# Two graph convolutions: the first round gathers rows of x instead of rows of a weighted table

## The chip, the cores and the metric

One core of one Trainium2 chip. The metric is the device time of one execution in microseconds (us), lower is better. The kernel is written by hand for the five engines of the core: TensorE (PE), VectorE (DVE), ScalarE (ACT), GpSimd (POOL) and SyncE (SP), which meet only at semaphores. Every engine works through its own list in order.

## What is computed

12,500 nodes with 128 features, 200,000 edges sorted by destination. Everything is fp32.

```python
def _rgcn_conv(x, src, dst, edge_type, edge_weight, W, root, bias):
    xj = x[src]
    m = zeros
    for r in range(4):
        m = m + (edge_type == r)[:, None] * (xj @ W[r])
    m = m * edge_weight[:, None]
    return segment_sum(m, dst, num_segments=N) + x @ root + bias

ew = (edge_weight - min) / (max - min + 1e-8)
h = relu(layernorm(x))
h = relu(_rgcn_conv(h, src, dst, edge_type, ew, W1, root1, b1))    # round 0
x = x + _rgcn_conv(h, src, dst, edge_type, ew, W2, root2, b2)      # round 1
h = relu(layernorm(x))
x = x + segment_sum(edge_weight[:, None] * h[src], dst) @ W.T + b  # round 2
```

So there are three rounds over all edges. Each fetches a row per edge by its source and adds it, weighted, to the edge's destination.

## The kernel before

**Stage.** Before the first round the kernel builds `table0` in DRAM: for each node the four products `h @ W1[r]`, 512 numbers. For that it loads x in sections of 12 tiles of 128 nodes, takes mean and variance on DVE (`statistics`), normalises on ACT (`normalise`), turns the tile on PE (`turn`), multiplies by W1 and root1 (`wide_and_own`), and stores the result (`table0_out`). In between, the four edge lists (type, source, destination, weight) are loaded, turned into columns, and scaled, and a flag says whether the fast path may be taken (`edge_lists`, `ranges`). The stage also puts `h @ root1 + b1` into `acc`, the sums of all nodes, which stay in SBUF as 128 features by 12,548 nodes.

**Rounds.** 200,000 edges are 1563 chunks of 128. POOL fetches one chunk per indirect DMA (`gather`, L343): 128 rows of 128 numbers, chosen by a column of `idx`. Four chunks make a group, four groups (16 chunks) a unit; there are 391 groups and 98 units, and also 98 tiles of 128 nodes. The rows of four units fit into the ring `rows`. Since the edges are sorted, the destinations of a group lie within a window of 48 nodes: DVE makes a 128x48 matrix per chunk that holds the edge's weight at its node's place (L850 compares, L857 weighs), PE multiplies rows by window and sums over the group (L658), and DVE adds the 48 columns to `acc` at the group's first node, which it reads from a list with `value_load` (L862, L865). In rounds 0 and 1 the code in `idx` is `4*src + type`, so that the table's row already has the right relation's weights in it.

**Finishing a tile.** Two units behind, ACT copies a tile of `acc` out (`prep`, L490), PE multiplies it by W2 (L635) and by root2 and adds x (L638, L640), DVE copies the products to `st` (L811), SP stores them as the next table. The next round's gathers start when the whole table is stored.

**Order.** The lists are written out by hand, the same for each unit: a Python function `unit` per engine, unrolled four times in a hardware loop. Nothing is scheduled by a tool.

Of the kernel before, what the change touches and what calls it, by code (L numbers as in the profile page):

```python
# [11 lines left out]
TS = 12  # L12
SS = 4
TB = 4
SB = TS // TB
# [4 lines left out]
def build(nc, x, src, dst, etype, weight, W1, root1, b1, W2, root2, b2, W3, b3, out):  # L20
# [18 lines left out]
    NS = -(-NT // TS)  # L39
    last_section = NT - (NS - 1) * TS  # L40
    NB = -(-NT // TB)
    CT = -(-C // P)
    MB = -(-CT // 4)
    LISTS = 4 * CT * P

    LIST_LOADS = (CT > 1) + (C - (CT - 1) * P > 1) + 1 + (tail_edges < P)
    assert D == P and RD == 512 and NU == NT and NT % 2 == 0 and last_units == 2 and NI > 4
    assert NG <= 512 and NS == 2 * SS + 1 and TS % TB == 0 and SB % 2 == 1 and MB >= 4
    assert last_section <= TB and ACC - LISTS >= 4 * TB * P

    table = [nc.dram_tensor(f"table{r}", (NT * P, RD if r < 2 else D), fp32, kind="Internal").ap() for r in range(3)]
    gathered = [t.rearrange("n (r d) -> (n r) d", d=D) for t in table]
# [3 lines left out]
    with ctx:  # L56
# [3 lines left out]
        def sem(name):  # L60
# [4 lines left out]
        lists = [acc[:, ACC - LISTS + a * CT * P:ACC - LISTS + (a + 1) * CT * P] for a in range(4)]  # L65

        src_col, code_col = sb("src_col", [P, C], i32), sb("code_col", [P, C], i32)
        key_col, rel = sb("key_col", [P, C]), sb("rel", [P, C])
# [8 lines left out]
        window = sb("window", [P, NSLOT, W])  # L77
        staged = [rows[:, j * TB * R:(j + 1) * TB * R, :].rearrange("p (t r) d -> p t (r d)", r=R) for j in range(SB)]

        x_st = sb("x_st", [P, SS, TS * D])  # L80
        hT4 = sb("hT4", [P, 2, TB * P])
        tile_T = sb("tile_T", [P, 2, P])
        tile_rows = sb("tile_rows", [P, 2, D])
        st = sb("st", [P, 2, RD])
        W1s, W2s = sb("W1s", [P, R, D]), sb("W2s", [P, R, D])
# [7 lines left out]
        iota = sb("iota", [P, P])  # L93
        eps = sb("eps", [P, 1])
        stats = sb("stats", [P, SS * TS, 6])
        mv = sb("mv", [P, SS * TS, 2])
        std, rstd, shift = sb("std", [P, SS * TS]), sb("rstd", [P, SS * TS]), sb("shift", [P, SS * TS])
        ext = sb("ext", [P, 5])
        extg = sb("extg", [P, 5])
# [3 lines left out]

        gwindow = window[:, 0:3, :].rearrange("p s w -> p (s w)")[:, 0:P]
        gtmp = sb("gtmp", [P, 4])

        bank = [ctx.enter_context(nc.psum_tensor(f"bank{k}", [P, 512], fp32)) for k in range(8)]
        own0_ps, turn_ps, wide_ps = bank[0:2], bank[2:4], bank[4:8]
        list_ps, base_ps, w3_ps = bank[4:8], bank[4], bank[5]
        agg_ps, fin_ps, own_ps = bank[0:4], bank[4:6], bank[6:8]  # L110

        s_list = [sem(f"s_list{k}") for k in range(4)]
        s_lists_go = sem("s_lists_go")
        s_weights = sem("s_weights")
        s_const = sem("s_const")
        s_cast = sem("s_cast")
# [3 lines left out]
        s_ext, s_extg = sem("s_ext"), sem("s_extg")  # L121
        s_flag = sem("s_flag")
        s_w3, s_w3c = sem("s_w3"), sem("s_w3c")
        s_step = sem("s_step")
        s_hold = sem("s_hold")

        s_x = [sem(f"s_x{k}") for k in range(SS)]
        s_stats, s_mv, s_std, s_rstd, s_shift = (
            sem(n) for n in ("s_stats", "s_mv", "s_std", "s_rstd", "s_shift"))
        s_norm = sem("s_norm")  # L130
        s_turn, s_hT = sem("s_turn"), sem("s_hT")
        s_wide, s_wide_d, s_wide_a = sem("s_wide"), sem("s_wide_d"), sem("s_wide_a")
        s_own0, s_own0_sb = sem("s_own0"), sem("s_own0_sb")
        s_table0 = [sem(f"s_table0_{k}") for k in range(SB)]

# [3 lines left out]

        s_prep, s_fin, s_fin_a, s_fin_d = (sem(n) for n in ("s_prep", "s_fin", "s_fin_a", "s_fin_d"))  # L140
        s_own, s_own_sb, s_zero = sem("s_own"), sem("s_own_sb"), sem("s_zero")
        s_load = [sem("s_load0"), sem("s_load1")]
        s_stored = [sem("s_stored0"), sem("s_stored1")]

        s_gidx, s_grow = sem("s_gidx"), sem("s_grow")
# [808 lines left out]
```

## Time and profile before

| | us |
|---|---|
| median of three runs (6095.79 to 6098.52) | 6098.4 |
| the profiled execution | 6097.32 |
| its span, first to last instruction | 6095.5 |
| POOL: from the start to the first gather | 185.35 |
| gathers of round 0, start of the first to start of round 1's first | 185.35 to 2155.64 |

The profile names each engine's busy time and, per line of the kernel, the count, the mean of one instruction in ns, and what ended the idle time in front of it. In a timeline row the first number is the start, the second the duration of the merged instructions.
### The profile page before, as it was taken

The page shows a single profiled execution, that of the slowest core. Times are in us where ns is not written, and L with a number is a line of the kernel's source. Part 1 is how long each engine was busy: PE and PEld are TensorE (multiplying, and loading weights), DVE is VectorE, ACT ScalarE, POOL GpSimd, SP SyncE. Part 2 cuts the span into 40 slices and gives each one's busy share as a digit, 9 for nine tenths or more (in the row PEclk, how much of TensorE's full clock was granted, in tenths as well). Part 3 has the DMA queues.
Part 4 walks back from the last instruction along what each step waited for, and adds up shares of the span by engine and source line. Part 5 has one row for each costly group of instructions (what it writes and reads, how often), then busy time and mean ns, then how long its engine had stood idle before and what let it go on. Part 6 is the DMA issues. An engine that isn't in the chain of part 4 may idle for free.

```text
span 6095.5 us, 44939 instructions
## 1 busy us (share of the span) xinstructions
PE 3463.2 (57%) x10661; PEld 2568.6 (42%) x10661; DVE 1105.8 (18%) x3166; ACT 276.2 (5%) x778; POOL 4450.1 (73%) x4709
## 2 busy tenths in 40 slices
PE   6666665666666655555555555554555555555555
PEld 3444444444444434444444444443444444444444
DVE  5211111111111111211212112111111111111111
ACT  4100000000000000000000000000000000000000
POOL 0577777777777767777777777777777777777777
PEclk9655555555555555555555555555555555555555
DMA  6322222222222222222222222222222222222222
GB/s 189 95 69 68 70 68 70 70 68 70 70 68 70 67 57 59 60 59 59 58 60 59 59 59 59 59 59 54 59 59 59 58 59 59 59 59 59 59 59 57
DMA packets 268429, 401.86 MB, mean 66 GB/s; under 512 B 85488, under 2 KB 168277, under 8 KB 268389
## 3 DMA queue, kind: packets, MB, share of 16 engines
q0 software_dynamic: 150048, 307.60, 20.0%
q1 hardware_dynamic: 110182, 89.89, 4.5%
q10 hardware_dynamic: 8158, 3.92, 0.3%
q8 instruction: 15, 0.25, 0.0%
q14 instruction: 26, 0.20, 0.0%
HBM read 330.44 MB, written 70.63 MB: 66 GB/s over the span
## 4 chain that ended last, share of the span: by engine, by line
POOL 72%; issue 24%; PE 2%; ACT 1%; DVE 0%; ACTq 0%; POOLq 0%; DMA 0%; DVEq 0%; SPq 0%
POOL rows L343 72%; PE bank L567 1%; ACT x_st L424 0%; PE bank L570 0%; ACTq L394 0%; PE bank L554 0%; POOLq L177 0%; DMA rows<-table,idx 0%; POOLq L360 0%; PE bank L635 0%; PE bank L591 0%; ACT acc L443 0%; POOLq L156 0%; ACTq L409 0%; DMA table<-rows 0%
## 5 line engine op out<-in xcount | busy, mean ns | idle before, releaser
L343 POOL DMA_INDIRECT rows<-table,idx x4689 | 4442.3, 947 | 1575.2 <-issue 1443.4
L658 PE MATMUL bank<-window,rows 128*128 128x48 f32 x9378 | 3008.5, 424 | 2571.8 <-DMA rows<-table,idx 2564.2
L658 PEld LDWEIGHTS bank<-window,rows 128*128 128x128 f32 x9378 | 2313.4, 309 | 3296.4 <-DMA rows<-table,idx 3185.5
L865 DVE TENSOR_TENSOR acc<-acc,bank 128x48 f32 x1173 | 239.0, 204 | 4864.6 <-PE bank L658 4625.1
L850 DVE TENSOR_TENSOR window<-iota,rel 128x768 f32<-128x768 f32 (+1 forms) x294 | 279.3, 950 | 0.0
L635 PE MATMUL bank<-W2s,tile_T 128*128 128x512 f32 x196 | 199.9, 1124 | 0.7 <-ACT tile_T L490 0.7
L857 DVE TENSOR_TENSOR window<-window,sw_col 128x768 f32<-128x768 f32 x196 | 187.6, 957 | 1.0
L490 ACT ACTIVATE tile_T<-acc 128x128 f32 (+1 forms) x294 | 89.7, 306 | 2148.9 <-DVE acc L865 2148.9
L497 ACT ACTIVATE acc<-bank,b2s 128x128 f32 (+1 forms) x98 | 36.0, 367 | 1744.5 <-PE bank L640 1744.5
L500 ACT ACTIVATE std<-mv,eps 128x1 f32<-128x1 f32 x98 | 28.8, 294 | 1777.1 <-DVE mv L817 1777.0
L638 PEld LDWEIGHTS bank<-tile_T,root2s 128*128 128x128 f32 x196 | 66.1, 337 | 101.3 <-issue 100.8
L567 PE MATMUL bank<-W1s,hT 128*128 128x512 f32 x196 | 92.7, 617 | 9.4 <-ACT hT L432 9.4
L857 DVE TENSOR_TENSOR window<-window,w_col 128x768 f32<-128x768 f32 x98 | 93.6, 955 | 0.1
L644 PE MATMUL bank<-W3T,tile_T 128*128 128x128 f32 x196 | 74.2, 484 | 2.4 <-ACT tile_T L490 2.4
L811 DVE COPY st<-bank 128x512 f32<-128x512 f32 x98 | 67.2, 686 | 4.3 <-PE bank L635 4.3
L638 PE MATMUL bank<-tile_T,root2s 128*128 128x128 f32 x196 | 62.2, 421 | 0.0
L640 PE MATMUL bank<-ident,tile_rows 128*128 128x128 f32 x196 | 61.8, 419 | 0.0
L725 DVE COPY rows<-bank 128x512 f32<-128x512 f32 x74 | 50.8, 690 | 48.4 <-PE bank L567 46.3
L846 DVE COPY idx<-code_col 128x16 int32 (+1 forms) x196 | 58.5, 301 | 0.9 <-issue 0.9
L567 PEld LDWEIGHTS bank<-W1s,hT 128*128 128x128 f32 x196 | 36.8, 198 | 47.9 <-issue 37.2
L644 PEld LDWEIGHTS bank<-W3T,tile_T 128*128 128x128 f32 x196 | 53.4, 333 | 2.7 <-ACT tile_T L490 2.7
L635 PEld LDWEIGHTS bank<-W2s,tile_T 128*128 128x128 f32 x196 | 53.5, 333 | 1.0 <-ACT tile_T L490 1.0
(82 smaller groups left out, 591.4 us busy)
## 6 DMA issues: line engine op xcount, KB each, us to landing
rows<-table,idx POOLq DMA_INDIRECT x4689, 2.5
table<-st SPq DMA_DIRECT2D x98, 256.0 KB, 2.4
table<-rows SPq DMA_DIRECT2D x24, 1024.0 KB, 4.5
table<-st SPq DMA_DIRECT2D x98, 64.0 KB, 1.7
x<-st SPq DMA_DIRECT2D x98, 64.0 KB, 1.6
tile_rows<-x SPq DMA_DIRECT2D x98, 64.0 KB, 2.1
tile_rows<-in_x_dram SPq DMA_DIRECT2D x97, 64.0 KB, 2.8
out_dram<-st SPq DMA_DIRECT2D x97, 64.0 KB, 2.1
```

Source lines behind the costliest of these rows:

```text
L343: eng.indirect_dma_start(out=rows[:, slot, :], out_offset=None, in_=gathered[r][:, :], in_offset=bass.IndirectOffsetOnAxis(ap=idx[:, slot: ...
L490: eng.activation(tile_T[:, s, :], columns(t), ACT.Relu if r == 0 else ACT.Copy).then_inc(s_prep, 1)
L567: eng.matmul(wide_ps[t][:, :], hT4[:, par, t * P:(t + 1) * P], W1s[:, :, :].rearrange("p r d -> p (r d)"), start=True, stop=True).then_inc ...
L635: eng.matmul(fin_ps[s][:, :], tile_T[:, s, :], W2s[:, :, :].rearrange("p r d -> p (r d)"), start=True, stop=True).then_inc(s_fin, 1)
L638: eng.matmul(own_ps[s][:, 0:P], root2s[:, :], tile_T[:, s, :], start=True, stop=False)
L640: eng.matmul(own_ps[s][:, 0:P], tile_rows[:, s, :], ident[:, :], start=False, stop=True).then_inc(s_own, 1)
L644: eng.matmul(fin_ps[s][:, 0:D], tile_T[:, s, :], W3T[:, :], start=True, stop=True).then_inc(s_fin, 1)
L658: ins = eng.matmul(agg_ps[v][:, q * W:(q + 1) * W], rows[:, slot, :], window[:, slot, :], start=(k == 0), stop=(k == n - 1))
L811: eng.tensor_copy(st[:, s, :], fin_ps[s][:, :]).then_inc(s_fin_d, 1)
L850: eng.tensor_tensor(window[:, v * UC:v * UC + n, :], iota[:, 0:W].unsqueeze(1).to_broadcast([P, n, W]), rel[:, bass.ds(c, n)].unsqueeze(2) ...
L857: eng.tensor_tensor(slots, slots, wt[:, bass.ds(c, n)].unsqueeze(2).to_broadcast([P, n, W]), ALU.mult).then_inc(s_window, 1)
L865: eng.tensor_tensor(a, a, agg_ps[v][:, q * W:(q + 1) * W], ALU.add).then_inc(s_acc, 1)
```

## The change

The table, its stage, the sections of x and their buffers are gone. Round 0 gathers rows of x itself, by source alone. What the stage did once per node is now done once per edge or per unit:

- DVE takes mean and variance of the four gathered chunks of a group (`mean_and_var`) and, in the first group of a unit, of one tile of x too; ACT takes the root and normalises the rows in place (`normalise`).
- The window is 192 wide: 48 nodes for each of the four relations. DVE makes it with one `tensor_scalar` per chunk (L890). PE multiplies rows by it into four half-unit banks (L632).
- ACT copies the sums of a half unit to SBUF (`sums_out`, L435), PE multiplies the four relations' parts by `W1[k]` and adds them up (`mix_unit`, L572), and DVE adds the result to `acc` (`adds`).
- The tile's own part, `h @ root1`, is made in the unit too: PE turns the normalised tile (L578), ACT copies it (L403), PE multiplies (L584), DVE adds (L831). `acc` is cleared at the start by ACT.
- A finished tile of round 0 is now handled one unit later, and ACT instead of DVE copies the 512 products out (L418).
- The first 64 gathers no longer wait for any list or flag: their indices come from a load of the first 128x128 sources, turned on PE. The casts of the lists leave POOL for ACT and DVE, and the maximum over partitions is taken with PE and DVE instead of POOL.

Rounds 1 and 2 keep their code. The core of the diff. On ACT:

```diff
+            def first_round():
+
+                def sums_out(u, v, h, w):
+                    eng.wait_ge(s_half, u * 2 + (h + 1))
+                    wait(eng, s_mix, u - 1)
+                    eng.activation(sums[:, v % 2, 2 * h:2 * h + w, :].rearrange("p g w -> p (g w)"),
+                                   half_ps[v % 2 * 2 + h][:, 0:w * RW], ACT.Copy).then_inc(s_sums, 1)
...
                 def unit(i, v):
+                    u = i * RING + v
...
+                    for q in range(UG):
+                        n = group_chunks(u, q) if q in groups_of(u) else 0
+                        g, p = u * UG + q, q % 2
+                        if n:
+                            root_of_var(g, p, n + (q == 0))
+                        if q == 0 and not first(u, 3):
+                            finish0(u - 3, (v - 3) % 2, i * 2 + (v - 3) // 2)
+                        if q < 2 and not first(u, 1):
+                            sums_out(u - 1, v - 1, q, 2)
+                        if q == 2:
+                            own_turned(u, v % 2)
+                        if n:
+                            eng.wait_ge(s_shift, g + 1)
+                            for k in range(n):
+                                slot = rows[:, v * UC + q * CG + k, :]
+                                ins = normalise(slot, slot, p, k)
+                            if q == 0:
+                                ins = normalise(h_rows[:, v % 2, :], x_rows[:, v, :], p, n)
+                            ins.then_inc(s_norm, 1)
+                        if q == UG - 1 and not first(u, 2):
+                            eng.wait_ge(s_acc, u * UG)
+                            eng.wait_ge(s_own0_add, u - 1)
+                            prep(0, u - 2, v % 2)
...
+            def finish0(t, s, n):
+
+                eng.wait_ge(s_fin, t + 1)
+                wait(eng, s_stored[s], n * 16)
+                eng.activation(st[:, s, :], wide_ps[:, :], ACT.Copy).then_inc(s_fin_a, 1)
+                eng.wait_ge(s_own, t + 1)
+                hold(eng)
+                eng.activation(columns(t), own_ps, ACT.Identity, bias=b2s[:, 0:1]).then_inc(s_own_sb, 1)
```

On PE:

```diff
+                    for q in range(UG):
+                        h = q // 2
+                        if q in groups_of(u):
...
+                            eng.wait_ge(s_norm, g + 1)
+                            for k in range(n):
+                                ins = eng.matmul(half_ps[v % 2 * 2 + h][:, q % 2 * RW:(q % 2 + 1) * RW], rows[:, v * UC + q * CG + k, :],
+                                                 wide[:, v % 2, q * CG + k, :], start=(k == 0), stop=(k == n - 1))
+                            if q % 2 == 1 or q == groups_of(u)[-1]:
+                                ins.then_inc(s_half, 1)
+                        if q == 1:
+                            own_turn(u, v % 2)
+                            if not first(u, 1):
+                                mix_unit(u - 1, v - 1, UG)
+                    own0(u, v % 2)
+                    if not first(u, 2):
+                        finish0(u - 2, v % 2, (v - 2) % XR)
```

On DVE:

```diff
+                            mean_and_var(g, p, sources)
...
+                            for k in range(n):
+                                c = u * UC + (q * CG + k)
+                                ins = eng.tensor_scalar(wide[:, v % 2, q * CG + k, :], iota[:, 0:RW], key0[:, bass.ds(c, 1)],
+                                                        sw_col[:, bass.ds(c, 1)], ALU.is_equal, ALU.mult)
+                            scale_and_shift(g, p, n + (q == 0))
+                        if q == 1 and not first(u, 1) and (not isinstance(u, int) or u + RING - 1 < NU):
+
+                            eng.wait_ge(s_half, u * 2)
+                            take_idx(src_col, u * UC + (RING - 1) * UC, (v - 1) % RING, chunks_of(u + RING - 1))
+                        if q == 2 and not first(u, 1):
+                            adds(u - 1, v - 1, UG)
+                        if q == 3 and not first(u, 1):
+                            eng.wait_ge(s_acc, u * UG)
+                            add_own0(u - 1)
```

**ScalarE, one unit in the loop of round 0.** In this order list, and in those below, a row is one instruction or a run of equal ones, with the semaphores it waits for. Before:

```order
L497 ISA [waits s_own]
L497 ACTIVATE acc<-bank,b2s 128x128
L513 ISA
L490 ISA [waits s_acc,s_fin]
L490 ACTIVATE tile_T<-acc 128x128
```

After, from the first group of a unit into its second:

```order
L393 ACTIVATE std<-mv,eps 128x5 [waits s_mv]
L153 ISA [waits s_fin]
L418 ACTIVATE st<-bank 128x512 [waits s_stored0]
L421 ACTIVATE acc<-bank,b2s 128x128 [waits s_own]
L433 ISA
L435 ACTIVATE sums<-bank 128x384 [waits s_mix,s_half]
L397 ACTIVATE rows<-rows,shift,rstd 128x128 [waits s_shift]
L397 ACTIVATE rows<-rows,shift,rstd 128x128 x3
L397 ACTIVATE h_rows<-x_rows,shift,rstd 128x128
L392 REGISTER_ALU
L393 ACTIVATE std<-mv,eps 128x4 [waits s_mv]
```

Two instructions per unit have become some thirty, and the copy of an earlier tile (L418, which waits for `s_fin` of PE) stands in front of the normalising of the unit's first rows and of the root of its second group.

**TensorE, the end of a unit and the start of the next, round 0.** Before, behind the sixteenth chunk:

```order
L152 REGISTER_ALU [waits s_prep]
L635 MATMUL bank<-W2s,tile_T 128x512 [waits s_fin_d]
L638 MATMUL bank<-tile_T,root2s 128x128 [waits s_own_sb]
L639 ISA
L640 MATMUL bank<-ident,tile_rows 128x128 [waits s_load0]
```

After, from the last group of a unit:

```order
L632 MATMUL bank<-win,rows 128x192 [waits s_norm,s_wide]
L632 MATMUL bank<-win,rows 128x192 x3
L582 REGISTER_ALU
L584 MATMUL bank<-hT,root1s 128x128 [waits s_own0_add,s_hT]
L590 MATMUL bank<-W2s,tile_T 128x512 [waits s_fin_a,s_prep]
L593 MATMUL bank<-tile_T,root2s 128x128 [waits s_own_sb]
L594 MATMUL bank<-ident,x_rows 128x128
```

The tile's product by W2, whose `s_fin` ACT waits for above, stands behind the last group's chunks, which wait for ACT's normalising (`s_norm`).

**VectorE, the adds and the last group of a unit, round 0.** Before, between two adds stood the work for the unit four ahead:

```order
L865 ISA [waits s_acc]
L865 TENSOR_TENSOR acc<-acc,bank 128x48
L846 ISA
L846 COPY idx<-code_col 128x16
L862 ISA
L862 TENSOR_LOAD base_i
L862 ISA x2
```

After, an add, then the last group:

```order
L822 ISA [waits s_own0_add,s_mix]
L822 TENSOR_LOAD base_i
L822 ISA x2
L825 ISA [waits s_acc]
L825 TENSOR_TENSOR acc<-acc,bank 128x48
...
L804 BN_STATS stats<-rows 128x6 [waits s_row31,s_row30,s_row28,s_row29]
L804 BN_STATS stats<-rows 128x6 x3
L806 REGISTER_ALU
L809 BN_AGGR mv<-stats 128x2 [waits s_stats]
L809 BN_AGGR mv<-stats 128x2 x3
```

The four adds of a unit now stand in a row, wait for `s_mix` of PE, and the statistics of the last group stand behind them.

## Rows read from the trace of the kernel before

**Rows 1.** The page: busy time of the engines, and the granted clock in 40 slices.

```profile
PE 3463.2 (57%) x10661; PEld 2568.6 (42%) x10661; DVE 1105.8 (18%) x3166; ACT 276.2 (5%) x778; POOL 4450.1 (73%) x4709
PEclk9655555555555555555555555555555555555555
```

**Rows 2.** The page: the chain that ended last, share of the span by engine.

```profile
POOL 72%; issue 24%; PE 2%; ACT 1%; DVE 0%; ACTq 0%; POOLq 0%; DMA 0%; DVEq 0%; SPq 0%
```

**Rows 3.** Groups by line: busy us, mean ns, idle before and its releasers.

```profile
L343 POOL DMA_INDIRECT rows<-table,idx x4689 | 4442.3, 947 | 1575.2 <-issue 1443.4 <-DMA table<-rows 118.2 <-DMA x<-st 13.5
...
L440 ACT ACTIVATE rows<-bank 128x512 f32<-128x512 f32 x24 | 14.2, 592 | 39.5 <-PE bank L567 39.5
...
L779 DVE TENSOR_SCALAR sw_col<-w_col,extg,wscale 128x1563 f32<-128x1563 f32 x1 | 1.1, 1093 | 0.0
```

**Rows 4.** Timeline of POOL up to the first gather: start us, us, idle before.

```profile
12.02 0.28 POOL L321 TENSOR_SCALAR_AFFINE_SELECT ident<-ident 128x128 f32<-128x128 f32 x1 [10.62 <-issue]
...
66.75 0.40 POOL L337 PARTITION_ALL_REDUCE extg<-ext  x1 [45.07 <-DVEq L768]
185.35 1.29 POOL L343 DMA_INDIRECT rows<-table,idx  x1 [118.20 <-DMA table<-rows]
```

**Rows 5.** Timeline of POOL where round 0 goes over to round 1.

```profile
2139.42 0.94 POOL L343 DMA_INDIRECT rows<-table,idx  x1 [0.30 <-issue]
2155.64 1.58 POOL L343 DMA_INDIRECT rows<-table,idx  x1 [15.28 <-issue]
```

**Rows 6.** Timeline of the stage: the edge lists on PE, statistics on DVE, normalising on ACT.

```profile
6.11 2.42 DVE L700 BATCH_NORM_STATS2 stats<-x_st 128x6 f32<-128x128 f32 x12 [5.96 <-DMA x_st<-in_x_dram]
8.67 0.90 DVE L706 BATCH_NORM_AGGREGATE mv<-stats 128x2 f32<-128x6 f32 x12
...
38.55 4.71 ACT L424 ACTIVATE x_st<-x_st,shift,rstd 128x128 f32<-128x128 f32 x12
...
44.32 3.30 PE L591 MATMUL bank<-ident,acc 128*128 128x128 f32 x26 [1.76 <-issue]
...
170.34 0.87 ACT L424 ACTIVATE x_st<-x_st,shift,rstd 128x128 f32<-128x128 f32 x2
```

**Rows 7.** Timeline of TensorE's loads at the low clock, 512 columns each.

```profile
72.38 0.33 PEld L567 LDWEIGHTS bank<-W1s,hT 128*128 128x128 f32 x1 [0.52 <-DVE rows L725]
73.23 0.33 PEld L567 LDWEIGHTS bank<-W1s,hT 128*128 128x128 f32 x1 [0.52 <-issue]
```

**Rows 8.** Timeline of PE and ACT at the end of a unit in round 0.

```profile
2128.81 2.04 PE L635 MATMUL bank<-W2s,tile_T 128*128 128x512 f32 x2
...
2131.82 0.37 ACT L497 ACTIVATE acc<-bank,b2s 128x128 f32<-128x128 f32 x1 [19.15 <-PE bank L640]
```

**Rows 9.** Timeline of ACT in round 1: the root, and the normalising that follows from it.

```profile
4104.35 0.29 ACT L500 ACTIVATE std<-mv,eps 128x1 f32<-128x1 f32 x1 [19.03 <-DVE mv L817]
4105.08 0.46 ACT L503 ACTIVATE st<-bank,shift,rstd 128x128 f32<-128x128 f32 x1 [0.43 <-DVE shift L825]
```

**Rows 10.** Timeline of DVE in round 0: adds and index copies.

```profile
1010.32 0.20 DVE L865 TENSOR_TENSOR acc<-acc,bank 128x48 f32 x1 [16.05 <-PE bank L658]
1010.47 0.17 DVE L846 COPY idx<-code_col 128x16 int32 x1
1011.32 0.20 DVE L865 TENSOR_TENSOR acc<-acc,bank 128x48 f32 x1 [0.68 <-issue]
...
1030.51 0.41 DVE L846 COPY idx<-code_col 128x16 int32 x1
...
2130.53 0.21 DVE L865 TENSOR_TENSOR acc<-acc,bank 128x48 f32 x1 [0.54 <-DVE acc L865]
```

**Rows 11.** Timeline of PE: a burst in the stage, with the idle time before it.

```profile
71.36 5.90 PE L567 MATMUL bank<-W1s,hT 128*128 128x512 f32 x8 [9.39 <-ACT hT L432]
```

**Rows 12.** Stretches of 1 us: their length, busy PE, PEld, DVE, ACT, POOL, then PEclk.

```profile
65.00:66.00 1.00, 0.00 (x0) 0.00 (x0) 1.00 (x1) 0.00 (x0) 0.00 (x0) 0.79 0.00 0
75.00:76.00 1.00, 1.00 (x3) 0.48 (x2) 0.69 (x1) 0.00 (x0) 0.00 (x0) 0.59 1.03 264
```

More of the change, by code:

```diff
@@ L11 @@
 W = 48
[L12 to L15, printed above, removed]
+XR = 4
 LN_EPS = 1e-5
@@ L160, in first, with units @@
             return isinstance(b, int) and b < n
-        def sections(eng, step):
-            for b in range(SS):
-                step(b, b, TS)
-            with eng.Fori(1, 2) as i:
-                for s in range(SS):
-                    step(i * SS + s, s, TS)
-            step(NS - 1, (NS - 1) % SS, last_section)
-        def units(eng, unit):
+        def units(eng, unit, whole=True):
             def body(i, n):
@@ L188, in tiles, with fours @@
                     tile(i * 2 + v, v, i)
+        def fours(eng, tile):
+            for v in range(XR):
+                tile(v, v, 0)
+            with eng.Fori(1, NT // XR) as i:
+                for v in range(XR):
+                    tile(i * XR + v, v, i)
+            for v in range(NT % XR):
+                tile(NT // XR * XR + v, v, NT // XR)
         def groups_of(u):
@@ L253, in _ @@
[L253 to L271 removed]
+            first_edges = src[0:P * P].rearrange("(p e) -> p e", e=P)
@@ L356, in fast @@
             def fast(r):
-                def unit(i, v):
-                    u = i * RING + v
-                    eng.wait_ge(s_idx, u + (r * NU + 1))
-                    hold(eng)
-                    for k in range(chunks_of(u)):
-                        gather(r, v * UC + k, s_row[v * UC + k])
                 table_ready(r)
-                units(eng, unit)
+                units(eng, lambda i, v: gather_unit(r, i, v), whole=r > 0)
             def general(r):
@@ L509, in unit @@
                     u = i * RING + v
-                    if not first(u, 2):
-                        finish(r, u - 2, v % 2, i * 2 + (v - 2) // 2)
+                    if r == 1 and not first(u, 2):
+                        finish1(u - 2, v % 2, i * 2 + (v - 2) // 2, NG)
                     if not first(u, 1):
@@ L787, in step @@
-            def step(b, s, n):
-                statistics(b, s, n)
-                if not first(b, 2):
-                    batch_out(b - 2, SB - 1, TB)
-                scale_and_shift(b, s, n)
-                if not first(b, 1):
-                    for j in range(SB - 1):
-                        batch_out(b - 1, j, TB)
-                if first(b, 2) and b == 1:
-                    edge_lists()
-                if isinstance(b, int) and b == NS - 1:
-                    ranges()
-            sections(eng, step)
@@ L921, in _ @@
+                (fours if r == 0 else tiles)(eng, tile)
             with eng.If(narrow == 1):
-                for r in range(3):
-                    fast(r)
+                first_round()
+                fast(1)
+                fast(2)
             with eng.Else():
```

893 lines of the change are left out of this document (467 added, 426 removed).

## The prediction

> **What bounds the kernel now.** I read the page first. POOL is busy 4450.1 us, more than any other engine, and does little but gathers [rows 1]; the chain that ended last lies on POOL for 72% and on its issue for 24% [rows 2]. So the views that count are the group of the gathers and POOL's timeline. A gather takes 0.947 us and the next starts 0.30 us later: 1.25 us per chunk, 20.0 us per unit of 16, whatever the others do [rows 3, 5]. Round 0's first gather starts at 185.35 us and its last at 2139.42; round 1 starts at 2155.64, 16.2 us later, when the last tiles are finished and stored [rows 4, 5]. TensorE waits for rows and mostly has its low clock, 0.5 in 38 of 40 slices [rows 1]. The stage before the first gather, 185 us, is all that the gathers don't cover, and the change goes for it. To be weighed is what it puts into round 0.
>
> **What goes.** The first 64 gathers need only the identity matrix, a turned 128x128 and a copy of indices. The identity is made at 12.02 us on POOL [rows 4], so I put the first gather at 14.3, with bounds of 13 and 18. If gathers alone set round 0, it would start 171 us earlier. The processing of rows still waits for the flag: turning the lists began at 44.32 and the maxima were there at 66.75, so 22.4 us [rows 4, 6]. In the changed kernel this can start once lists are loaded and cast, for which I take 20 us (bounds 12.3 and 30); scaling of the weights (1.09 us, rows 3), the three-relation key, the maximum by way of PE and some fifteen tiny instructions add about 9. Processing starts at 52 us (bounds 45 and 62). The 64 gathers last until 94, and the first new indices come at about 72, so POOL doesn't pause there.
>
> **What comes, by engine.** Against 20.0 us per unit:
> - ACT: normalising. Twelve rows take 4.71 us and two take 0.87, so 0.384 each further row; four take 1.64, five 2.02 [rows 6]. Seventeen per unit with four roots of 0.29 [rows 9], a 512-wide copy of 0.59 [rows 3], two of 384, and three small ones: 10.5 us.
> - PE: at the low clock a 512-wide instruction takes 0.85 [rows 7], so by columns 192 take 0.32 and 128 take 0.21; two instructions per product. Sixteen chunks 10.2, four mixes 2.6, the turned tile and root1 0.9, W2, root2 and x 2.6: 16.3 us low, half of that high. The array's load (0.33) hides behind 512 columns in rows 7; if it did not hide behind 192, PE would need over 20.
> - DVE: twelve statistics 2.42 and twelve aggregations 0.90 [rows 6], so 1.4 for a group with its gap; four windows of 192. Such a window costs between 0.13 (192/1563 of 1.093, rows 3) and 0.30 (that and a small instruction's 0.17, rows 10); I take 0.2, since instructions in a run overlap. Reciprocal and shift 0.44 (4104.64 to 4105.08, rows 9). That is 2.6 per group (2.3 to 3.1), 10.6 per unit, plus four adds, an index copy and the tile's add: about 15.5.
>
> So no engine is full. If only sums counted, round 0 would stay bound by the gathers.
>
> **The circle.** They don't, because the engines wait for each other in a ring, and each list is in order. Follow one unit from the moment t when DVE has the shift of its last group:
> 1. ACT normalises the group: 1.7 with the handoff.
> 2. PE, whose list has W2 behind this group: handoff and first load 0.3, eight instructions 2.55, root1 0.43, W2 2.04 [rows 7, 8]. `s_fin` at t + 7.0. PE has idled some 5 us before this (steps 5 and 6), so I give it the low clock: PE had nothing to do from 61.97 to 71.36 [rows 11], and between 65 and 66 its clock fell (0.79, rows 12).
> 3. ACT waits for exactly that in front of the next unit's first rows. From W2's end (2130.85) to the update of `acc` 0.97 [rows 8], the update 0.37, `sums_out` 0.45 (between 0.3 and the 0.59 of rows 3), five rows 2.02, then root to normalising 0.73 [rows 9], four rows 1.64: the second group is normalised at `s_fin` + 6.2.
> 4. PE: the first group's chunks from +3.9. Low clock: 2.75, then 2.55 for the second group, 0.43 for the turn, 2.55 for the mix, 0.2 to drain: mixed at `s_fin` + 12.4. High clock all through: +9.3, waiting for ACT. Rising on the way: the burst of rows 11 began at 71.36, and at 75 to 76 the clock rose (0.59, rows 12), 4.5 us in; so here at +8.4, and the mix ends at +10.5.
> 5. DVE waits for the mix, then makes four adds in a row. An add costs 0.75 (idle 0.54 and 0.21) to 1.00 (1010.32 to 1011.32) [rows 10]. In the kernel before, idle reading hid beside window work; here nothing lies between. 3.5 (3.0 to 4.0).
> 6. The last group stands behind them: 2.6. Then t again.
>
> Sum: 1.7 + 5.3 + 10.5 + 3.5 + 2.6 = **23.6 us per unit**; with the high clock from `s_fin` on 22.4, with the low clock throughout 25.5. Between step 2's burst and step 4's lie 3 us of idle PE, less than the idle time after which it fell in rows 12, so units in which it rose in the first burst may keep it: I take two units of 23.6 to one of 22.4, 23.2. That is above 20.0, so POOL idles in round 0, about 3 us per unit.
>
> **Sum.** Start 52; the first three units, which finish no tile, 12 + 17 + 18 = 47; 95 x 23.2 = 2204; the drain 18 (16.2 before [rows 5]; now sums, mix and adds lie in it too). Round 1's first gather at 2321 instead of 2155.64: +165. Rounds 1 and 2 keep code and pace. The profiled execution took 6097.32 us, 1.8 over its span and 1.1 under the median; 6097.3 + 165 = **6263 us**, 2.7% slower. It breaks even where 52 + 47 + 95 T + 18 = 2155.6, T = 21.5 us.
>
> **Rivals.**
> - *Faster: the gathers stay the bound.* If the ring takes no more than 20.0 us, round 0 is 14.3 + 1955 (185.35 to 2139.42 and one gather) + 22 of drain = 1991, and the time 6097.3 - 164 = 5933. Its place is step 2: with the high clock there 2.8 instead of 5.3, the ring is 1.7 + 2.8 + 9.3 + 3.5 + 2.6 = 19.9. For it: such a state keeps itself up, since rows then come in groups each 5 us, and PE's idle gaps are shorter than the one in which the clock fell [rows 11, 12]. Against it: processing starts with 64 rows queued and PE idle 5 us in each unit, and the ring has no slack to catch up. Under 21.5 it is faster at all. 0.21.
> - *Low clock throughout.* 25.5 per unit: 52 + 47 + 2422 + 18 = 2539, +383, 6481. For it: PE has 0.5 now almost always [rows 1]. Against: bursts of 5 to 8 us come in each unit, and such a burst raised it [rows 11, 12]. 0.09.
> - *POOL and DVE hold each other up.* An index copy took 0.17 in one place and 0.41 in another, where a gather was under way [rows 10]; the gathers beside stayed at 0.947 on the mean [rows 3]. There is one such copy per unit now, and there will be 16 windows from one SBUF operand besides. If DVE pays 0.24 for each, only step 6's four count: +1.0 on T, 6358. If POOL pays a window's 0.26 per gather, a gather is 1.51 and the round 14.3 + 2360 + 22 = 2396, +241, 6338, even where the ring is short. Chance 0.08. The Trainium skill ("SBUF — State Buffer", Who interferes with whom) says that copies and `tensor_scalar` in a 2-port mode take a port pair shared with GpSimd as an exclusive lock, and that whoever comes second waits for the whole instruction; rows 10 agree for DVE as the one that waits, and no row here shows POOL as that one for a copy.
> - *A short ring that still binds*, each step at its short end, T = 20.5 to 21.9: 6007 to 6140. 0.12, half of it faster.
>
> **How the numbers follow.** Forecast 0.50 (T from 21.9 to 24.7, 6140 to 6405), the rivals as given. This kernel's measurement can tell 0.2%, 12 us, from no change; that is 0.13 us of T. Faster: 0.21 and half of 0.12, 0.27. Same: 0.04. Slower: 0.69. For 8 in 10 the range must hold the gather-bound case and most of the low-clock one: 5925 to 6450. The forecast's own range is 6140 to 6405.
>
> **What would show it.** First gather near 14 us. In round 0, POOL idle before the first gather of a unit, by about 3 us, released by DVE's index copy and its busy share near 0.65 rather than 0.75. ACT's copy L418 with a wait of several us for PE L590; DVE's L825 waiting for PE L572; PEclk between 0.6 and 0.8 in round 0 and 0.5 after. Round 1's first gather near 2320. It is wrong if POOL keeps 1.25 us in round 0 (the ring closes in 20), if a window takes over 0.4, or if PE's 192 columns don't hide the load of 128 (a chunk then 1.07 instead of 0.64).

## The result, and the profile after

The changed kernel took 6215.95 us (median of 4 runs, 6209.53 to 6230.38), the kernel before 6097.23 (6095.79 to 6098.52): a ratio of 1.0198, with a 95% interval of 1.018 to 1.0216. It is 119 us slower. The forecast was 6263, with its own range from 6140 to 6405. The profiled execution took 6216.04 us, with a span of 6214.1. Ratios below are all to the kernel before on the same chip; differences between two changed kernels are taken from their ratios, times 6097.

From the page of the changed kernel: busy time (answers to [rows 1]), three rows of the span in 40 slices, and the chain that ended last ([rows 2]).

```profile
PE 3413.4 (55%) x11399; PEld 2722.7 (44%) x11399; DVE 1935.0 (31%) x8362; ACT 1124.7 (18%) x3047; POOL 4451.5 (72%) x4697
...
DVE  6555555555555531122211222111111111111111
...
POOL 7766666666666637777777777776777777777776
PEclk7887777777777765555555555555555555555555
...
POOL 47%; issue 20%; PE 17%; ACT 6%; DVE 5%; DVEq 4%; ACTq 1%; POOLq 0%; DMA 0%; SPq 0%
```

POOL has the same work as before (4451.5 against 4450.1 us), but in the first 14 slices, which are round 0, its share is mostly down to 6 from 7, and no other engine is near full. The chain went from POOL 72% to 47%, and PE, ACT and DVE, which had 3% together, now have 28%. No single engine took POOL's place; the chain changes engines many times.

Groups by line on the changed kernel: busy us, mean ns, idle before and its releaser. The first two answer to [rows 3], L343.

```profile
L304 POOL DMA_INDIRECT rows<-table,idx x3126 | 2961.0, 947 | 1044.1 <-issue 1030.5
...
L304 POOL DMA_INDIRECT rows<-in_x_dram,idx x1563 | 1488.4, 952 | 705.7 <-issue 451.6
L632 PE MATMUL bank<-win,rows 128*128 128x192 f32 x3126 | 885.6, 453 | 960.1 <-ACT rows L397 667.0
...
L890 DVE TENSOR_SCALAR win<-iota,key,sw_col 128x192 f32<-128x192 f32 x1563 | 506.5, 384 | 4.7 <-issue 4.5
```

A gather costs what it did. What grew is POOL's idle time in round 0, and the waits say for whom. Waits of the changed kernel: us in total, times, longest.

```profile
DVE acc L825 <- PE bank L572: 353.3, 98, 5.3
ACT st L418 <- PE bank L590: 339.5, 98, 4.9
...
POOL rows L304 <- DVE idx L858: 251.7, 85, 3.8
```

The first two are the two waits of the circle, once per unit each, 3.6 and 3.5 us on the mean. The third is POOL's price: in 85 units it waits for new indices. One such place, and both ends of round 0, on POOL's timeline (they answer to [rows 4, 5]):

```profile
1.21 0.28 POOL L296 TENSOR_SCALAR_AFFINE_SELECT ident<-ident 128x128 f32<-128x128 f32 x1 [0.25 <-POOL ident L294]
...
5.26 1.10 POOL L304 DMA_INDIRECT rows<-in_x_dram,idx  x1 [2.35 <-DVE idx L727]
...
1200.70 0.94 POOL L304 DMA_INDIRECT rows<-in_x_dram,idx  x1 [3.29 <-DVE idx L858]
...
2196.01 0.94 POOL L304 DMA_INDIRECT rows<-in_x_dram,idx  x1 [0.30 <-issue]
2275.39 0.94 POOL L304 DMA_INDIRECT rows<-table,idx  x1 [78.44 <-issue]
```

Round 0's first gather is 180.1 us earlier than before, and round 1's is 119.7 later (2275.39 against 2155.64). That is the whole difference of the two times: rounds 1 and 2 take as long as they did, to 1.2 us.

One turn of the circle on the changed kernel, first on PE, then on ACT, then on DVE (t is 1211.82, the end of DVE's shift, L817).

```profile
1213.64 2.90 PE L632 MATMUL bank<-win,rows 128*128 128x192 f32 x8 [6.07 <-ACT rows L397]
1216.33 0.64 PE L584 MATMUL bank<-hT,root1s 128*128 128x128 f32 x2
1216.76 1.09 PE L590 MATMUL bank<-W2s,tile_T 128*128 128x512 f32 x2
...
1221.31 5.46 PE L632 MATMUL bank<-win,rows 128*128 128x192 f32 x16 [3.02 <-ACT h_rows L397]
1226.56 0.42 PE L578 MATMUL bank<-ident,h_rows 128*128 128x128 f32 x1
1226.77 1.65 PE L572 MATMUL bank<-sums,W1s 128*128 128x192 f32 x8
```

```profile
1211.85 1.65 ACT L397 ACTIVATE rows<-rows,shift,rstd 128x128 f32<-128x128 f32 x4 [1.12 <-DVE shift L817]
...
1216.81 0.30 ACT L393 ACTIVATE std<-mv,eps 128x5 f32<-128x5 f32 x1 [3.03 <-DVE mv L809]
1217.98 0.60 ACT L418 ACTIVATE st<-bank 128x512 f32<-128x512 f32 x1 [0.86 <-PE bank L590]
1218.50 0.37 ACT L421 ACTIVATE acc<-bank,b2s 128x128 f32 x1
1218.77 0.48 ACT L435 ACTIVATE sums<-bank 128x384 f32<-128x384 f32 x1
1219.14 1.64 ACT L397 ACTIVATE rows<-rows,shift,rstd 128x128 f32<-128x128 f32 x4
```

```profile
1206.21 0.20 DVE L825 TENSOR_TENSOR acc<-acc,bank 128x48 f32 x1 [3.34 <-PE bank L572]
1207.05 0.20 DVE L825 TENSOR_TENSOR acc<-acc,bank 128x48 f32 x1 [0.63 <-DVE acc L825]
...
1208.71 0.20 DVE L825 TENSOR_TENSOR acc<-acc,bank 128x48 f32 x1 [0.63 <-DVE acc L825]
1208.99 0.87 DVE L804 BATCH_NORM_STATS2 stats<-rows 128x6 f32<-128x128 f32 x4
1210.01 0.38 DVE L809 BATCH_NORM_AGGREGATE mv<-stats 128x2 f32<-128x6 f32 x4
1210.31 1.22 DVE L890 TENSOR_SCALAR win<-iota,key,sw_col 128x192 f32<-128x192 f32 x4
1211.44 0.17 DVE L815 RECIPROCAL rstd<-std 128x4 f32<-128x4 f32 x1
1211.65 0.17 DVE L817 SCALAR_TENSOR_TENSOR shift<-mv,rstd 128x4 f32<-128x4 f32 x1
```

Read them as a ring. DVE has the last group's shift; ACT normalises; PE works behind it and comes to W2 (L590); ACT, which holds the next rows, first waits for W2 (L418); then it normalises, PE takes up after 3.02 us of idle time, and its mix (L572) ends; DVE, which stands at its adds (L825), makes four of them, and only then the statistics of the group that started all this. While one engine is in the ring the others mostly stand.

### The profile page after: what moved, and what is told of

Its sections match the earlier page's. It is cut to its first block, busy times and chain, and to the rows that moved or that the text cites. A ratio compares the mean times of both kernels' runs of the same rounds, so it can differ in the third digit from the quotient of the medians.

```text
span 6214.1 us, 58678 instructions
## 1 busy us (share of the span) xinstructions
PE 3413.4 (55%) x11399; PEld 2722.7 (44%) x11399; DVE 1935.0 (31%) x8362; ACT 1124.7 (18%) x3047; POOL 4451.5 (72%) x4697
## 4 chain that ended last, share of the span: by engine, by line
POOL 47%; issue 20%; PE 17%; ACT 6%; DVE 5%; DVEq 4%; ACTq 1%; POOLq 0%; DMA 0%; SPq 0%
POOL rows L304 47%; PE bank L632 11%; ACT rows L397 5%; DVEq L822 3%; PE bank L572 2%; PE bank L590 2%; DVE win L890 2%; DVE stats L804 1%; PE bank L584 1%; ACT h_rows L397 1%; DVE mv L809 1%; DVE acc L825 1%; ACT st L418 0%; DVE shift L817 0%; DVEq L825 0%
## 5 line engine op out<-in xcount | busy, mean ns | idle before, releaser
L304 POOL DMA_INDIRECT rows<-table,idx x3126 | 2961.0, 947 | 1044.1 <-issue 1030.5
L660 PE MATMUL bank<-win,rows 128*128 128x48 f32 x6252 | 2062.9, 430 | 1789.6 <-DMA rows<-table,idx 1784.5
L660 PEld LDWEIGHTS bank<-win,rows 128*128 128x128 f32 x6252 | 1565.2, 311 | 2311.9 <-DMA rows<-table,idx 2211.9
L304 POOL DMA_INDIRECT rows<-in_x_dram,idx x1563 | 1488.4, 952 | 705.7 <-issue 451.6
L632 PE MATMUL bank<-win,rows 128*128 128x192 f32 x3126 | 885.6, 453 | 960.1 <-ACT rows L397 667.0
L825 DVE TENSOR_TENSOR acc<-acc,bank 128x48 f32 x1173 | 240.2, 205 | 3757.4 <-PE bank L660 3095.7
L632 PEld LDWEIGHTS bank<-win,rows 128*128 128x128 f32 x3126 | 766.2, 273 | 1044.3 <-issue 1044.0
L397 ACT ACTIVATE rows<-rows,shift,rstd 128x128 f32<-128x128 f32 x1563 | 641.6, 483 | 123.2 <-DVE shift L817 116.1
L890 DVE TENSOR_SCALAR win<-iota,key,sw_col 128x192 f32<-128x192 f32 x1563 | 506.5, 384 | 4.7 <-issue 4.5
L804 DVE BATCH_NORM_STATS2 stats<-rows 128x6 f32<-128x128 f32 x1563 | 341.0, 281 | 96.1 <-issue 66.3
L809 DVE BATCH_NORM_AGGREGATE mv<-stats 128x2 f32<-128x6 f32 x1759 | 172.9, 158 | 72.4 <-DVE stats L804 20.7
L913 DVE TENSOR_TENSOR win<-iota,rel 128x768 f32<-128x768 f32 x196 | 186.2, 950 | 0.0
L572 PE MATMUL bank<-sums,W1s 128*128 128x192 f32 (+1 forms) x784 | 152.4, 340 | 0.0
L590 PE MATMUL bank<-W2s,tile_T 128*128 128x512 f32 x196 | 148.1, 849 | 3.7 <-ACT tile_T L410 3.7
L572 PEld LDWEIGHTS bank<-sums,W1s 128*128 128x128 f32 x784 | 137.5, 208 | 4.4
L418 ACT ACTIVATE st<-bank 128x512 f32<-128x512 f32 x98 | 58.5, 597 | 339.5 <-PE bank L590 339.5
L435 ACT ACTIVATE sums<-bank 128x384 f32<-128x384 f32 x196 | 93.6, 478 | 0.0
```

The costliest lines, as they stand in the source:

```text
L304: eng.indirect_dma_start(out=rows[:, slot, :], out_offset=None, in_=gathered[r][:, :], in_offset=bass.IndirectOffsetOnAxis(ap=idx[:, slot: ...
L397: return eng.activation(out_rows, in_rows, ACT.Relu, bias=shift[:, p, k:k + 1], scale=rstd[:, p, k:k + 1])
L572: ins = eng.matmul(mix_ps[:, 0:w], W1s[:, k, :], rhs(k), start=(k == 0), stop=(k == R - 1))
L590: eng.matmul(wide_ps[:, :], tile_T[:, s, :], W2s[:, :, :].rearrange("p r d -> p (r d)"), start=True, stop=True).then_inc(s_fin, 1)
L632: ins = eng.matmul(half_ps[v % 2 * 2 + h][:, q % 2 * RW:(q % 2 + 1) * RW], rows[:, v * UC + q * CG + k, :], wide[:, v % 2, q * CG + k, :], ...
L660: ins = eng.matmul(agg_ps[v][:, q * W:(q + 1) * W], rows[:, slot, :], window[:, slot, :], start=(k == 0), stop=(k == n - 1))
```

## The experiments

The theory (ring): in round 0 each unit takes as long as that ring, TensorE's clock included, and no engine's load. Rivals: VectorE's load with its sixteen windows; VectorE and the gathers holding each other up; a clock that is a passenger; ScalarE's load.

**1. Take W2's result later (fin_later).** In ScalarE's unit:

```diff
-                        if q == 0 and not first(u, 3):
-                            finish0(u - 3, (v - 3) % 2, i * 2 + (v - 3) // 2)
                         if q < 2 and not first(u, 1):
                             sums_out(u - 1, v - 1, q, 2)
...
                             ins.then_inc(s_norm, 1)
+                        if q == 1 and not first(u, 3):
+                            finish0(u - 3, (v - 3) % 2, i * 2 + (v - 3) // 2)
```

> ScalarE takes the 512-wide result of W2 (and waits for it) after it has normalised the next unit's second group, not before the first. Theory (a ring of waits sets round 0): the 6.2 us from W2's end to the second group leave the ring, normalising (done at t + 8) runs beside TensorE's W2 (t + 6.3), and the ring is t + 7.0, two groups, turn and mix 8.1 low or 4 to 6 high or rising, adds 3.3, last group 2.85: 17 to 19.5 us, under the gathers' 20.0. Round 1's first gather at 5.3 + 1563 x 1.25 + 30 = 1990 instead of 2275, the time 5930; with the low clock throughout the ring is 21.3 and the time about 6080. Rival load (VectorE's windows and statistics, or VectorE and the gathers holding each other up): nothing of that changes, so 6216 within 15.

Measured: 5929.65 us, ratio 0.9727 (0.9711 to 0.9743). Round 0's gathers in the stretch from 300 to 1900 us; the columns are busy us, mean ns, idle before, first of this kernel:

```profile
L304 POOL DMA_INDIRECT rows<-in_x_dram,idx x1281 | 1211.5, 946 | 390.4 <-issue 390.4
```

and of the changed kernel:

```profile
L304 POOL DMA_INDIRECT rows<-in_x_dram,idx x1123 | 1067.1, 950 | 534.2 <-issue 322.7 <-DVE idx L858 211.5
```

1600 us over 1281 gathers is 1.249 us each, the gathers' own pace, and the wait for DVE's indices is gone. In the same 1600 us 158 more gathers are made, and the statistics, windows and matmuls of 158 more chunks beside them, so neither VectorE's load nor a contention set the pace. Round 1's first gather came at 1990.14 us (1990 expected). TensorE's clock is higher here too, 0.82 on the mean against 0.75 (the columns are those of experiment 7):

```profile
300.00:1900.00 1600.00, 911.19 (x3928) 771.68 (x3929) 1001.81 (x5152) 810.66 (x2170) 1209.93 (x1281) 0.82 0.25 69
```

That alone doesn't explain the gain: in experiment 7 a clock of 0.85 with the ring closed gives 65 us, not 287.

**2. Add later (adds_later).** In VectorE's unit, behind the last group's statistics and windows:

```diff
-                        if q == 2 and not first(u, 1):
+                        if q == 3 and not first(u, 1):
                             adds(u - 1, v - 1, UG)
```

> VectorE makes the four adds of the unit before after its last group, not ahead of it. Theory (ring): the last group's 2.85 us and its normalising 1.7 leave the ring; it is now mix, adds 3.3, the tile's preparation 0.7, root1 and W2 2.5, then 10.5 (9.3 to 12.4) from W2's end to the mix: 17.3 us (16.1 to 19.2), under the gathers' 20.0; the time 5930 (to 5960), round 1's first gather near 1990. Rival load or contention: same instructions on every engine, so 6216 within 15. Rival 'TensorE's clock alone': unchanged too.

Measured: 5931.56 us, ratio 0.973 (0.9713 to 0.9746), round 1 at 1994.83. Opening the ring at another place, on another engine, gives the same.

**3. and 4. The same work inside and outside the ring (copy_in, copy_off).**

In copy_in the two copies stand behind the wait for W2; copy_off has the same two lines ahead of `finish0`.

```diff
                         if q == 0 and not first(u, 3):
                             finish0(u - 3, (v - 3) % 2, i * 2 + (v - 3) // 2)
+                            for k in range(2):
+                                eng.activation(key_col[:, k * RD:(k + 1) * RD], W2s[:, :, :].rearrange("p r d -> p (r d)"), ACT.Copy)
```

> Two more 512-wide copies (0.59 us each, to a buffer that nothing reads) on ScalarE in each unit from the fourth on, just behind the copy of W2's result, where the ring passes. Theory (ring): all of it shows, 2 x 0.59 x 95 = +112 us over the changed kernel, 6328 (6315 to 6345). Rival ScalarE's load is not the bound and there is no ring through it (VectorE's load or contention sets the unit): +0 to +20.

> The same two copies on ScalarE, but ahead of its wait for W2's result instead of behind it. ScalarE has nothing to do there from about t + 2.6 to t + 6.3. Theory (ring): 0 (up to +10) against the changed kernel, 6216 to 6226. Rival (ScalarE's load sets the unit): +112 as with the copies behind the wait.

Measured: copy_in 6322.1 us, 1.037 (1.0353 to 1.0387), 105 us more than the changed kernel (112 expected); a unit takes 23.89 us on the mean of 95 against 22.74, 1.15 more, and the two copies last 1.14. copy_off 6197.62 us, 1.0157 (1.014 to 1.0174): no cost, even 25 us less. The same two instructions in the two places, on ScalarE's timeline of copy_in:

```profile
1229.63 0.60 ACT L418 ACTIVATE st<-bank 128x512 f32<-128x512 f32 x1 [3.83 <-PE bank L592]
...
1230.42 1.14 ACT L448 ACTIVATE key_col<-W2s 128x512 f32<-128x512 f32 x2
```

and of copy_off, where they fill idle time that was there:

```profile
1244.61 1.13 ACT L447 ACTIVATE key_col<-W2s 128x512 f32<-128x512 f32 x2
1248.82 0.60 ACT L418 ACTIVATE st<-bank 128x512 f32<-128x512 f32 x1 [3.08 <-PE bank L592]
```

In 78 of the 95 units with copies ScalarE still waits for W2 behind them, 0.5 to 3.6 us. In the other 17, where VectorE comes late (last section), the copies end 0.3 to 0.6 us behind W2's end.

**5. and 6. Windows inside and outside the ring (win_q3, win_q1).**

These two kernels leave out a part of the sums; in win_q1 the condition is `q == 1`.

```diff
-                            for k in range(n):
-                                c = u * UC + (q * CG + k)
...
+                            if q == 3 and not isinstance(u, int):
+                                eng.sem_inc(s_wide)
+                            else:
+                                for k in range(n):
+                                    c = u * UC + (q * CG + k)
...
+                                ins.then_inc(s_wide, 1)
                             scale_and_shift(g, p, n + (q == 0))
```

> The changed kernel without the four weighted windows of each unit's last group (from the fifth unit on; TensorE multiplies by what stood there, so this part of the sums is left out). That group's windows lie in the ring, behind the adds. Theory (ring): 4 x 0.33 = 1.3 us less per unit, x 94 = -122 us against the changed kernel (-105 to -135), near 6094. Rival (VectorE and the gathers hold each other up on a shared port, or VectorE's load): the same, but then the twin, without the second group's windows, gains as much.

> The twin: the changed kernel without the four windows of each unit's second group (same part left out, same count). There VectorE waits for ScalarE's root until t + 9.4 in any case, with its windows long done. Theory (ring): 0 (-20 to +20, the spread that TensorE's clock gives this kernel), 6216. Rival load or contention: as much as the last group's, about -122.

Measured: win_q3 6162.79 us, 1.0087 (1.007 to 1.0104), 68 us under the changed kernel where 122 were expected; win_q1 6180.13 us, 1.0114 (1.0092 to 1.0137), 51 under it where none was expected. Neither theory had these numbers. VectorE's timeline of win_q3 shows why the first is half of what I gave it:

```profile
1203.16 0.87 DVE L804 BATCH_NORM_STATS2 stats<-rows 128x6 f32<-128x128 f32 x4
1204.19 0.38 DVE L809 BATCH_NORM_AGGREGATE mv<-stats 128x2 f32<-128x6 f32 x4 [0.15 <-DVE stats L804]
1204.93 0.18 DVE L815 RECIPROCAL rstd<-std 128x4 f32<-128x4 f32 x1 [0.37 <-ACT std L393]
```

Without windows the group takes 2.15 us from its statistics to the shift's end (1203.16 to 1205.15 and 0.16), with them 2.83 (1208.99 to 1211.65 and 0.17); over 93 units the means are 2.19 and 2.86. The windows had covered ScalarE's root; now VectorE waits 0.37 for it. They were worth 0.67 and not 1.3: times 94, 63 us.

For win_q1 the expectation of 0 was missed. The windows were not on the path: the shift of the second group starts 3.83 us after W2's end with them and 3.84 without, on ScalarE's root. What got shorter is TensorE's stretch from W2's end to the end of the mix, 9.53 us on the mean against 9.82. The single values of the unit are those of the changed kernel (23.2, 23.6, 22.2, 23.1, 21.5, 23.0, 21.1 us in turns), but 31 of its 95 units are under 22 us against 14 in the changed kernel, and 22 in copy_off. These kernels move between a few patterns of TensorE's clock, and in what share of the units each comes has changed. The four runs of win_q1 alone lie between 6165 and 6194 us. So on this ring a difference of up to 50 us with no instruction in the ring changed isn't a cost, and the total of win_q3 can't confirm the 0.67 by itself; the group's duration does. What picks the pattern stays open.

**7. and 8. Keep TensorE busy in its waits (pe_fill, pe_fill_more).** The products go to a PSUM bank that the next unit overwrites.

pe_fill_more makes four instead of three of them here, and two more behind PE's `finish0`.

```diff
+                        if q == 2 and not first(u, 1):
+                            for _ in range(3):
+                                eng.matmul(half_ps[(v + 1) % 2 * 2][:, :], root1s[:, :],
+                                           W2s[:, :, :].rearrange("p r d -> p (r d)"), start=True, stop=True)
                         if q == 1:
                             own_turn(u, v % 2)
```

> The changed kernel with three more 512-wide products per unit on TensorE behind the third group (root1 by W2, to a PSUM bank that the next unit overwrites), where it waits 7 to 8 us for the adds and the last group. They take 2.5 us at the high clock, 5.1 at the low. Theory (ring, the clock being part of it): the granted clock in round 0 rises from 0.75 to over 0.9 and the ring goes from 22.7 towards its high-clock value, 4.5 to W2's end, 9.3, 3.3 and 2.85: 20.0 us (to 21.2): 5935 to 6070, 5990 taken. Rival (the clock is no part of it: the wait chain is of fixed handoffs and other engines): 6216 or up to 100 more, TensorE having more to do.

> The changed kernel with four more 512-wide products per unit on TensorE behind the third group and two more behind W2 and root2, so that both of its waits (7 to 8 us for the adds, 3 us for ScalarE) are filled for the larger part at the high clock. With three products in one of the waits only, the clock went from 0.75 to 0.84 and units of 21.1 us alternated with units of 23.0 to 23.4, in which it fell on the way. Theory (ring with the clock in it): granted clock over 0.95 in round 0, every unit at most 21.1, and with W2 at the high clock too (t + 4.4 instead of t + 6) 19.5, so the gathers bind: 5935, up to 6010 if W2's burst stays low. Rival (the clock is a passenger, and the fill only gained by chance): no further gain on 6150, or a loss of up to 150 by TensorE's longer list.

Measured: pe_fill 6162.3 us, 1.0091 (1.0074 to 1.0107), 65 less than the changed kernel but not the 226 that I took, and outside the range of 5935 to 6070: the clock rose only to 0.85. pe_fill_more 6000.64 us, 0.9844 (0.9827 to 0.986), 216 less, inside its range. The stretch from 300 to 1900 us: its length, busy PE, PEld, DVE, ACT, POOL, then PEclk, first of the changed kernel,

```profile
300.00:1900.00 1600.00, 908.09 (x3429) 793.09 (x3428) 876.89 (x4490) 702.76 (x1890) 1066.13 (x1123) 0.75 0.23 61
```

then of pe_fill,

```profile
300.00:1900.00 1600.00, 1049.73 (x3960) 816.32 (x3960) 899.77 (x4614) 723.85 (x1947) 1095.53 (x1153) 0.85 0.23 63
```

and of pe_fill_more:

```profile
300.00:1900.00 1600.00, 1175.46 (x4761) 819.05 (x4759) 976.54 (x4992) 780.92 (x2106) 1194.55 (x1257) 0.96 0.25 68
```

TensorE has more to do each time and round 0 gets shorter. A unit of pe_fill_more at the high clock from W2 to the mix, on PE:

```profile
1213.44 1.54 PE L632 MATMUL bank<-win,rows 128*128 128x192 f32 x8 [2.81 <-ACT rows L397]
...
1215.04 1.02 PE L590 MATMUL bank<-W2s,tile_T 128*128 128x512 f32 x2
...
1216.34 1.88 PE L648 MATMUL bank<-W2s,root1s 128*128 128x512 f32 x4
1219.56 1.54 PE L632 MATMUL bank<-win,rows 128*128 128x192 f32 x8 [1.33 <-ACT h_rows L397]
```

Eight instructions of 192 columns take 1.54 us where they took 2.90, and such units take 19.5 to 19.8 us, the 19.9 that the prediction gave its faster rival. They alternate with units of 21.0 to 21.6, in which W2's burst still starts low, so the mean is 20.50. The clock is part of the ring: from 22.74 to 20.50 us, 2.2 us of each unit. They come off where TensorE works: the way to W2's end takes 5.25 us on the mean instead of 6.44, from there to the end of the mix 8.72 instead of 9.82, and the adds and the last group what they took.

**9. What the early start is worth (late_gather).** On top of fin_later, POOL waits for the flag ahead of its first 64 gathers:

```diff
+            eng.wait_ge(s_flag, 1)
+            narrow = eng.value_load(flag[0:1, 0:1], min_val=0, max_val=1)
...
             for v in range(RING):
                 gather_unit(0, 0, v)
...
-            eng.wait_ge(s_flag, 1)
-            narrow = eng.value_load(flag[0:1, 0:1], min_val=0, max_val=1)
```

> The kernel with ScalarE's copy of W2's result moved behind the second group (the gathers are its bound), and POOL waiting for the flag before the first gather instead of after the first 64. This separates what the early first gather is worth. Theory: where gathers set the round each us of start shows: first gather at 48.5 instead of 5.3, +43 us, 5973 (5968 to 5978). Rival (the start is covered by the processing that can't begin before 49 anyway): 0 to +20, since only the 20 us in which the first unit is gathered show.

Measured: 5979.36 us, 0.9792 (0.9776 to 0.9808), 40 us over fin_later by the ratios. First gather at 48.25 instead of 5.28, round 1 at 2031.92, 41.8 later. Once the gathers set the round, the start shows nearly in full.

**10. Both moves (both_later).** The edits of experiments 1 and 2 together.

> Both moves together: ScalarE takes W2's result behind the second group, VectorE makes the adds behind the last. Either move alone gives 5930, bound by the gathers at 1.25 us. Theory: the ring is shorter still, but it no longer sets anything: 5930 (5925 to 5940), round 1's first gather near 1990. Rival (each move removed a part of what still limits, round 0 isn't at the gathers' own pace): up to 30 us less.

Measured: 5932.08 us, 0.9731 (0.9715 to 0.9747), round 1 at 1991.82. Nothing is added to either move alone: the ring is out of it. The version to keep is fin_later, 2.7% faster than the kernel before and 4.6% than the changed one (5929.65 over 6215.95).

## Why the prediction was right

The forecast was the likeliest case, and its mechanism is the one that the runs show: opening the ring at either of two places (experiments 1 and 2) gives the gathers' own pace. The size came out in part by luck, since errors inside the unit cancelled. By its own sum:

- *Start.* Predicted 52 and 47 for three units, 99. Statistics began at 49.28, and the third unit was done at 97.28.
- *The drain.* Predicted 18. From the end of the last unit, a short one (2257.20), to round 1's first gather (2275.39) it is 18.2.
- *Per unit.* Predicted 23.2, measured (2257.20 - 97.28) / 95 = 22.74. 95 x 0.46 is 44 us of the 46 by which the forecast was too high for round 1 (2321 against 2275). This is the mis-sized term.
- *Inside it.* The steps in us, from t, the end of the last group's shift; measured are the mean and range of 93 units:

| | predicted | measured |
|---|---|---|
| t to W2's end | 7.0 | 6.44 (5.92 to 6.86) |
| W2's end to the end of the mix | 10.5 or 9.3, two to one: 10.1 | 9.82 (8.60 to 10.75) |
| end of the mix to the first add | not in the sum | 0.89 (0.78 to 0.99) |
| first add to the last group's statistics | 3.5 | 2.78 (2.52 to 2.89) |
| statistics to the end of the shift | 2.6 | 2.86 (2.81 to 2.98) |
| sum | 23.2 | 22.79 |

  I had the adds too long by 0.7, the way to W2's end by 0.6 and the one to the mix by 0.3; against that the group was too short by 0.3, and the handoff from the mix to the first add, 0.9, was missing (only 0.2 to drain stood in the mix). The net is the 0.4.
- *The window.* I took 0.2 of bounds 0.13 and 0.30. Four in a row take 1.22 to 1.39, so 0.31 to 0.35 each: just over the upper bound. It mattered little, since windows in the last group cover ScalarE's root (0.67 net, experiment 5) and elsewhere VectorE waits anyway.
- *The clock.* I took rises on the way, which is what happened: 0.75 in the stretch from 300 to 1900. W2's burst began low and rose in some units, and in others stayed low to its end (1.91 us for L590 at 1193.60 against 1.09 at 1216.76). Behind ScalarE's 3 us the clock was kept in 13 units of 95 and not in one of three, and those take 21.0 to 21.6 us (the short last one 17.9) and not 22.4; the others take 22.0 to 23.6. I took more such units, at a smaller gain each, and that the two give nearly the right mean is luck.
- *The first gather.* Predicted 14.3 (13 to 18), measured 5.26. The 10.62 us ahead of the identity [rows 4] were no price of its instructions, and they went. It cost the forecast nothing, since gathers weren't the bound. The other signs came: POOL waits 3.0 us in each of 85 units for VectorE's index copy and is busy 0.67 of the stretch from 300 to 1900.

The rivals. *Gathers stay the bound*: wrong for this kernel, and nearly right on its price: with the ring opened it was 5930 for 5933 predicted, where a start 9 us too late met a drain 5 us too short (27 us from the last gather's end to round 1). *Low clock throughout*: not met. *POOL and DVE hold each other up*: this happens, but at a small part of its price, and it doesn't set the round: in fin_later gathers run at 946 ns and 1.249 us with all windows in place. In the changed kernel 106 of the gathers after the first 100 us last 0.98 to 1.09 us, each of them beside a window, as the one that starts within the windows of 1210.31:

```profile
1210.69 1.07 POOL L304 DMA_INDIRECT rows<-in_x_dram,idx  x1 [0.30 <-issue]
```

The others take 0.944, so the whole is some 9 us of POOL's time. VectorE pays too: the last group's four windows take 1.25 us on the mean and 1.21 at least, 0.04 of T where this rival had 1.0. By the rule of the Trainium skill ("SBUF — State Buffer", Who interferes with whom) a window in a two-port mode would block a gather's descriptor work for its whole length. The trace shows at most 0.15 us beside windows that last 1.22 in a row; whether they run in such a mode no run here shows. *A short ring that still binds*: its range of 20.5 to 21.9 is that of 12 single units of the 95, but not of the mean.

## What to carry to other kernels

Sum the loads of the engines, and then draw the ring of their waits: with every engine at most 67% busy (the stretch from 300 to 1900), the period can still be set by who stands behind whom in each list. If a wait for a late product stands ahead of work that others need, move it one step back; here one moved call was worth 287 us, and the same time put inside or outside of the ring cost 105 us or nothing. Before a small difference on such a ring is explained, look whether TensorE's clock changed its pattern. And check a sum step by step: here the unit as a whole was right to 2% while single steps were off by up to 0.9 us.

## What was not expected of the hardware

- The clock locks to the ring. In the changed kernel a unit takes one of a few times (21.1, 21.5, 22.2, 22.9, 23.2, 23.6 us) in fixed turns, four units long for most of round 0; in copy_in nearly all are between 23.8 and 24.0. TensorE kept 1.00 through 1230.5 to 1233.9 without work, and fell within 1220 to 1221 after some 2 us without work (its last matmul had ended at 1218.29); so the length of one idle stretch didn't decide by itself.
- At the turn of the loop over four units VectorE stands for 3 us, with nothing to wait for that the profile shows:

```profile
1215.12 0.87 DVE L804 BATCH_NORM_STATS2 stats<-rows 128x6 f32<-128x128 f32 x4 [2.99 <-issue]
```

It comes each fourth unit (1030.83, 1123.04, 1215.12) and is hidden here, since ScalarE waits for W2 until 1217.98; only 0.86 us of that wait were left in this unit. Where the ring is open it shows: in fin_later one unit in four takes about 21.2 us, and the 64 gathered rows ahead make it good.
- An index copy waits for a gather only if it starts late in it. The prediction took the copy of 0.41 us as the one beside a gather and the copy of 0.17 as the one without [rows 10]; POOL's timeline of the kernel before has a gather in both places:

```profile
1010.00 0.95 POOL L343 DMA_INDIRECT rows<-table,idx  x1 [0.30 <-issue]
...
1029.97 0.94 POOL L343 DMA_INDIRECT rows<-table,idx  x1 [0.30 <-issue]
```

Of the 89 copies between 300 and 2130 us, 51 start 0.51 to 0.63 us after their gather, last 0.32 to 0.43 us and end within 0.01 us of its end; the other 38 start 0.36 to 0.51 us after it and last 0.17 to 0.18. In the changed kernel none of 80 copies lies beside a gather, since POOL waits for them, and all take 0.17 to 0.18.
